# Attention and FFN block on eight cores: all of V as fp32 matmuls, V first in the queue, zero-point work moved into attention

### Which function is being tuned?

```python
x = x + cross_attention(layernorm(x), ctx)     # 32 query heads, 8 KV heads, d_k 128, rope on q and k, additive mask
x = x + ffn(layernorm(x))

# cross_attention, x and ctx 128x512 per core, fp32
q = rope(xn @ wq)        # wq 512x4096
k = rope(ctx @ wk)       # wk 512x1024
v = ctx @ wv             # wv 512x1024
out = softmax(q @ k.T / sqrt(128) + mask) @ v @ wo      # wo 4096x512

# ffn, int32 weights 0..15 with scales and zero points per group of 128 rows
w = (w_int - z) * s      # gate, up 512x1792; down 1792x512
y = (silu(xn @ gate) * (xn @ up)) @ down
```

### Which lines change?

All of V becomes whole: the second V chunk is no longer split, so the high and low parts of the turned ctx (cT_hi, cT_lo) go too. In the queue x and the rope tables move behind the second K chunk, the mask behind the first q chunk, the scale and zero-point rows behind the second q chunk, and the zero-point rows' way out to DRAM and back behind the second and fourth out-projection chunks. TensorE projects the first V chunk before it turns K and x, and turns the second half of K after the second V chunk. VectorE does the rope of the first K chunk before the layer norm of x, and the zero-point and scale work moves to cycles 0 and 1 of attention, on ScalarE to cycle 0.

```diff
-        self.whole = chunk.kind in ("k",) + FFN_KINDS or (chunk.kind, chunk.index) == ("v", 0)
+        self.whole = chunk.kind in ("k", "v") + FFN_KINDS
...
-                if c is CHUNK["k", 0]:
+                if c is CHUNK["k", 1]:
                     sp.dma_start(x_in[:, :], io["x"]).then_inc(s_x, 16)
                     for dst, src in ((cos_t, "cos"), (sin_t, "sin")):
                         sp.dma_start(dst[:, :], io[src]).then_inc(s_tables, 16)
-                if c is CHUNK["k", 1]:
+                if c is CHUNK["q", 0]:
+                    sp.dma_start(mask_t[:, :], io["mask"]).then_inc(s_mask, 16)
+                if c is CHUNK["q", 1]:
                     load_rows()
-                if c is CHUNK["v", 0]:
-                    sp.dma_start(mask_t[:, :], io["mask"]).then_inc(s_mask, 16)
-                if c is CHUNK["q", 2]:
+                if c is CHUNK["o", 1]:
                     zero_points_out()
-                if c is CHUNK["q", 4]:
+                if c is CHUNK["o", 3]:
                     zero_points_in()
...
-            nc.scalar.copy(cT_hi[:, :, :], ps[:, BANK_X, :].rearrange("p (t q) -> p t q", t=KT)).then_inc(s_c_hi, 1)
             seed_rstd(0)
-            zero_point_hi()
             x_hi()
-            scale_hi()
             keep_qT(0)
-            hi_pieces(CHUNK["v", 1].pieces)
+            keep_v(0)
+            hi_pieces(CHUNK["q", 0].pieces[:1])
             keep_qT(1)
-            keep_v(0)
-            hi_pieces(CHUNK["q", 0].pieces)
             keep_v(1)
+            hi_pieces(CHUNK["q", 0].pieces[1:])
             for t in CYCLES:
                 q, o = cycle_pieces(t)
+                if t == 0:
+                    zero_point_hi()
+                    scale_hi()
...
             dve.wait_ge(s_x, 16)
             statistics(0, x_in[:, :])
...
             rope(0)
+            normalise_x()
             rope(1)
             x_lo()
...
-            lo_pieces(CHUNK["v", 1].pieces + CHUNK["q", 0].pieces)
+            lo_pieces(CHUNK["q", 0].pieces)
             for t in CYCLES:
                 q, o = cycle_pieces(t)
+                if t == 0:
+                    zero_points()
+                if t == 1:
+                    zero_points_lo()
+                    scales_lo()
...
-                product(proj_bank(c) if kind == "k" else value_bank(c), CHUNK[kind, c], (cT_hi, cT_lo, cT),
+                product(proj_bank(c) if kind == "k" else value_bank(c), CHUNK[kind, c], (None, None, cT),
                         True, True)
...
             project_kv("k", 0)
             project_kv("k", 1)
+            project_kv("v", 0)
+            turn_roped(0)
             turn_x()
-            turn_roped(0)
-            project_kv("v", 0)
+            project_kv("v", 1)
             turn_roped(1)
-            project_kv("v", 1)
```

More of the change, by code:

```diff
@@ L193, in build @@
             cT = sb(a, "cT", [P, KT, SEQ])
-            cT_hi = sb(a, "cT_hi", [P, KT, SEQ], F32R)
-            cT_lo = sb(a, "cT_lo", [P, KT, SEQ], F32R)
             cos_t = sb(a, "cos_t", [P, DK])
@@ L254, in build @@
         s_hi, s_lo, s_lo_pool = sem("s_hi"), sem("s_lo"), sem("s_lo_pool")
-        s_ctxT, s_c_sb, s_c_hi, s_c_lo = sem("s_ctxT"), sem("s_c_sb"), sem("s_c_hi"), sem("s_c_lo")
+        s_ctxT, s_c_sb = sem("s_ctxT"), sem("s_c_sb")
         s_var, s_lnv, s_seed, s_chain = sem("s_var"), sem("s_lnv"), sem("s_seed"), sem("s_chain")
@@ L684, in _, with normalise_x @@
                                     ident[0:SCALE_PARTS, SCALE_LO:SCALE_PARTS], ALU.add).then_inc(s_pick, 1)
+            def normalise_x():
+                newton(0)
+                link(nc.vector.tensor_tensor(rstd[:, 0:1], rstd[:, 0:1], nt[:, 0:1], ALU.mult))
+                settle()
+                link(nc.vector.scalar_tensor_tensor(out=nmr[:, :], in0=mv[:, 0, 0:1], scalar=-1.0, in1=rstd[:, 0:1],
+                                                    op0=ALU.mult, op1=ALU.mult))
+                settle()
+                nc.vector.tensor_scalar(xn[:, :], x_in[:, :], rstd[:, 0:1], nmr[:, 0:1], ALU.mult, ALU.add
+                                        ).then_inc(s_xn, 1)
@@ new lines, in zero_points, with zero_points_lo, scales_lo @@
+            def zero_points():
+                dve.wait_ge(s_rows, 16 * ROW_LOADS)
+                nc.vector.tensor_tensor(zt[:, :], zt_z[:, :], zt[:, :], ALU.mult).then_inc(s_zmul, 1)
+            def zero_points_lo():
+                dve.wait_ge(s_zhi, 1)
+                nc.vector.tensor_tensor(zt_lo[:, :], zt[:, :], zt_hi[:, :].bitcast(F32), ALU.subtract
+                                        ).then_inc(s_zlo, 1)
+            def scales_lo():
+                dve.wait_ge(s_scale_hi, 1)
+                low = slice(SCALE_LO, SCALE_PARTS)
+                nc.vector.tensor_tensor(scale_hl[low, :], scales[low, :], scale_hl[low, :].bitcast(F32), ALU.subtract
+                                        ).then_inc(s_scale_lo, 1)
@@ L685, in _ @@
             dve.wait_ge(s_x, 16)
             statistics(0, x_in[:, :])
[L688 to L702, removed]
             rope(0)
+            normalise_x()
             rope(1)
             x_lo()
-            dve.wait_ge(s_zhi, 1)
-            nc.vector.tensor_tensor(zt_lo[:, :], zt[:, :], zt_hi[:, :].bitcast(F32), ALU.subtract).then_inc(s_zlo, 1)
@@ L869, in turn_x @@
                 pe.wait_ge(s_xn, 1)
-                pe.wait_ge(s_c_lo, 1)
+                pe.wait_ge(s_c_sb, 1)
                 turn(ps[:, BANK_X, :], lambda n: xn[:, n * P:(n + 1) * P], KT, s_xT)
```

### What did one profiled run look like?

The page is one execution under the profiler, slowest core; times in us unless marked ns, Lnnn a source line. Parts: engine busy times, 40 slices in busy tenths (PEclk is TensorE's granted clock), DMA queues, the critical chain, the costliest instruction groups (busy, mean ns, idle before and its releaser), DMA issues.

```text
span 166.2 us, 1882 instructions; the slowest of 8 cores (158.9 to 166.2 us)
## 1 busy us (share of the span) xinstructions
PE 145.8 (88%) x580; PEld 96.5 (58%) x580; DVE 114.3 (69%) x179; ACT 72.6 (44%) x151; POOL 61.5 (37%) x56
## 2 busy tenths in 40 slices
PE   5959289985795999999969998999989999999992
PEld 4613135753684786868646775786446666555540
DVE  1045915399999899999994475737686868677521
ACT  3200234964285999877461799703411111101100
POOL 8200000396509896969663459740000000000000
PEclk9999957999999999999996899999999999999999
DMA  5899999995899999999999866780686200000001
GB/s 163 142 322 281 305 299 330 348 288 121 215 349 226 329 328 392 264 275 332 314 324 309 298 198 138 216 264 19 161 281 179 79 0 0 0 0 0 0 0 63
DMA packets 14022, 33.87 MB, mean 204 GB/s; under 512 B 1514, under 2 KB 6698, under 8 KB 14000
## 3 DMA queue, kind: packets, MB, share of 16 engines
q1 hardware_dynamic: 13868, 33.63, 67.5%
q10 hardware_dynamic: 144, 0.13, 0.2%
HBM read 33.32 MB, written 0.43 MB: 203 GB/s over the span
## 4 chain that ended last, share of the span: by engine, by line
PE 46%; DVE 21%; issue 12%; DMA 8%; ACT 6%; SPq 4%; POOL 1%; DVEq 0%; ACTq 0%
PE ps L803 25%; DMA raw<-in_wv 8%; PE ps L852 6%; DVE w_lo L577 6%; DVE roped L645 5%; PE ps L924 3%; PE ps L864 3%; DVE roped L642 3%; PE ps L823 2%; ACT w_hi L408 2%; PE ps L816 2%; PE ps L829 2%; DVE probs L654 2%; DVE turned L636 2%; SPq L348 2%
## 5 line engine op out<-in xcount | busy, mean ns | idle before, releaser
L372 POOL TENSOR_TENSOR w_lo<-raw,w_hi 128x1024 fp32r<-128x1024 f32 x16 | 41.1, 2580 | 34.4 <-ACT w_hi L408 34.4
L577 DVE TENSOR_TENSOR w_lo<-raw,w_hi 128x1024 fp32r<-128x1024 f32 x18 | 29.9, 1663 | 10.4 <-ACT w_hi L408 10.4
L408 ACT CAST w_hi<-raw 128x1024 fp32r<-128x1024 f32 x34 | 34.2, 1047 | 6.4 <-DMA raw<-in_wv 4.1
L591 DVE TENSOR_TENSOR raw<-raw,ps 128x448 f32<-128x448 int32 (+1 forms) x46 | 28.4, 639 | 9.2 <-PE ps L852 9.0
L803 PE MATMUL ps<-raw,xT 128*128 128x448 f32 x64 | 29.1, 540 | 0.1
L852 PE MATMUL ps<-scale_hl,pick 110*128 110x448 f32 (+1 forms) x46 | 27.2, 609 | 0.7 <-ACT sg L521 0.5
L384 POOL TENSOR_SCALAR probs<-probs,recip 128x128 f32<-128x128 f32 x32 | 16.0, 517 | 13.2 <-DVE recip L663 13.2
L803 PE MATMUL ps<-raw,cT 128*128 128x512 f32 x24 | 14.7, 754 | 5.2 <-DMA raw<-in_wv 3.0
L803 PEld LDWEIGHTS ps<-raw,xT 128*128 128x128 f32 x64 | 12.1, 191 | 5.6 <-issue 4.7
L645 DVE TENSOR_TENSOR roped<-roped,turned 128x512 f32<-128x512 f32 x10 | 13.9, 1388 | 0.3
L803 PE MATMUL ps<-raw,hT 128*128 128x512 f32 x28 | 13.8, 592 | 0.0
(11 more groups left out here) (104 smaller groups left out, 198.8 us busy)
## 6 DMA issues: line engine op xcount, KB each, us to landing
raw<-in_wq SPq DMA_DIRECT2D x16, 512.0 KB, 16.8
raw<-in_wo SPq DMA_DIRECT2D x16, 512.0 KB, 19.4
raw<-in_gate_w SPq DMA_DIRECT2D x8, 448.0 KB, 11.1
raw<-in_up_w SPq DMA_DIRECT2D x8, 448.0 KB, 8.3
raw<-in_down_w SPq DMA_DIRECT2D x6, 512.0 KB, 4.2
raw<-in_wk SPq DMA_DIRECT2D x4, 512.0 KB, 8.4
raw<-in_wv SPq DMA_DIRECT2D x4, 512.0 KB, 13.5
raw<-in_down_w SPq DMA_DIRECT2D x2, 256.0 KB, 4.4
```

The source lines that it names most:

```text
L372: nc.gpsimd.tensor_tensor(split_of(w_lo, p), raw_of(p), split_of(w_hi, p).bitcast(F32), ALU.subtract).then_inc(s_lo_pool, 1)
L408: nc.scalar.copy(split_of(w_hi, p), raw_of(p)).then_inc(s_hi, 1)
L577: nc.vector.tensor_tensor(split_of(w_lo, p), raw_of(p), split_of(w_hi, p).bitcast(F32), ALU.subtract).then_inc(s_lo, 1)
L591: nc.vector.tensor_tensor(block, block.bitcast(I32), scale_bank(b), ALU.mult).then_inc(s_mul, 1)
```

### How long did it take before?

| | |
|---|---|
| time, median of 3 | 169.04 us (168.61 to 180.01) |
| profiled execution, slowest core | 168.15 us, span 166.2 us (core 2) |
| spans of the 8 cores | 158.9 to 166.2 us |
| busy, share of the span | PE 88%, DVE 69%, ACT 44%, POOL 37% |
| DMA | 33.87 MB, mean 204 GB/s |
| granted TensorE clock, core 2, 20 to 30 us | 0.66 (1.00 in the 10 us before and after) |
| queue waits for zp_down<-zt_lo (L332) | 7.3 us, once |
| ScalarE's w_hi waits for in_wq, after 20 us | 2.3 us, 2 times |

### Did it help?

Run time went up by 1.3%.

The changed kernel takes 169.84 us (median of 20 runs) against 168.49 us for the kernel before (20 runs): ratio 1.0126, 95% interval 1.009 to 1.0163. Seven of the 20 executions before and two of the 20 after took over 175 us, and as every ratio here leaves slow executions out, 1.0126 is more than the quotient of the two medians. The forecast was a gain of 2.1 us; the change costs about as much.

What follows compares the result with a forecast made beforehand. The prediction took weight arrival, then VectorE, as the bound where the change acts. Its terms, -2.5 - 1.3 + 1.1 + 1.1 - 0.5 = -2.1 us, turned 169.0 into 166.9 us, range 163.8 to 170.3 us.

Steps and rivals of the forecast that it cites:

- V would arrive 2.5 us earlier: First stage, DMA queue: with 0.35 MB of scale and zero-point rows no longer ahead of V, V arrives sooner, -2.5 us.
- the low clock go from half of the cores that had it (1.3 us): TensorE, V's first product: a shorter gap avoids the low clock, costing 2.6 us, on about half the affected cores, -1.3 us.
- The second V chunk as fp32 would cost 1.1 us: TensorE, second V chunk's product: about 4.1 us as fp32 in place of 3.0 us split, +1.1 us.
- The step that failed first: First stage: V's earlier arrival (-2.5 us) and the avoided low clock (-1.3 us) were counted in full toward the kernel's time.
- The step that made it a loss: VectorE, 40 to 60 us: 1.4 us of zero-point and scale work moves into the stretch it bounds, +1.1 us.
- The queue's wait would move behind more weights (0.5 us): DMA queue: its 7.3 us zero-point wait moves later, taking part of ScalarE's 2.3 us of q waits along, -0.5 us.
- The rival: First stage: V no earlier, low-clock fp32 matmuls delay K's transposes and q's casts; 172.6 us; over 2% slower given 0.12.

### Why was the prediction wrong?

The forecast was 166.9 us, 2.1 us faster, and the kernel became 1.26% slower. The main cause is where the zero-point and scale work was put. With that work moved ahead of the third q chunk, into a wait that both engines have anyway, and all else of the change kept, the ratio to the kernel before fell from 1.0126 to 0.9952 (to 1.0007 if no execution is left out), by 2.0 to 2.9 us. That takes the loss away. The forecast gain is missing for a second reason, the arrival of the third q chunk.

- **V would arrive 2.5 us earlier, and the low clock go from half of the cores that had it (1.3 us).** Right in kind, wrong in both sizes. V's product starts at 16.6 instead of 21.3 us (means over the 8 cores), 4.7 us earlier; the 0.35 MB of rows that left the place ahead of V, at the 250 to 300 KB per us that the prediction read, would make 1.2 to 1.4 us, so the 2.5 us had no working behind it. The product takes 3.74 instead of 4.68 us, 0.9 us less, and at most 4.1 us on any core, where four took 5.2 to 6.7 us before. With the rows put back ahead of V it started at 20.7 us again, so the rows did it. On the core where it took 6.67 us before, in a stretch of 10 us with a granted clock of 0.66, it now takes 3.76 us. Of TensorE's two levels, 1.2 and 2.4 GHz, the lower one had come in after its 3.0 us wait for V.
- **The second V chunk as fp32 would cost 1.1 us.** It takes 3.60 us in place of 3.0 us, 0.6 us more, and that does not show at the end. Where no rows stand ahead of V, and the zero-point work is in that wait, the kernel with fp32 V in its new place and the one with V as before lie at 0.9952 and 0.993, which cannot be told apart. The Trainium skill says in "FP8 and Floating Point Precision", section "TensorE Precision Notes", that true fp32 is four passes through the array. The trace agrees in direction and not in size: the split form has three products, four to three would be 1.33, and 3.60 to 3.0 us is 1.2.
- **The step that failed first: the gain of the start was carried to the end.** The sum added 2.5 and 1.3 us as if what follows V were bound by V. It was bound by the arrival of the third q chunk, which was cast at 35.5 us before and 35.7 us after. Up to 36 us the cores had received 9.66 MB before and 9.59 MB after (means), and the same transfers stand ahead of that chunk in both orders. The 4.0 us that q's first product had gained became waiting: ScalarE's waits for q weights went from 4.2 to 7.5 us a core. In a kernel that leaves out the load of the second V chunk (its product reads the first one's weights instead), 1 MB less ahead of q, the third q chunk was cast at 31.9 us and the time fell by 1.9% from the changed kernel's; so the arrival was a real bound there, not an idle wait.
- **The rows' delay was not taken away but moved.** They now stand directly ahead of the third q chunk, and there 5.9 us passed between the landing of the weights ahead of them and that of the chunk, 2.5 us before the change. With the rows put back ahead of V, and the rest of the change kept, it was 1.3 us and the chunk landed at 33.2 instead of 35.7 us. So it is not the bytes alone that held the chunk back. A kernel with the rows behind that chunk was not run.
- **The step that made it a loss: the moved work was counted by its busy time on VectorE alone, 1.1 us.** That term was right for VectorE: from the first group's maxima to the third's, cores at the full clock take 12.0 us in the four kernels measured with this work in cycles 0 and 1, and mostly 10.9 to 11.1 us in the four without it there. What it left out is the order of two engines. In cycle 0 ScalarE stands before the cast of zt and waits 2.8 us, on all eight cores, for a product that VectorE makes only behind a rope; with its two casts (1.0 us) this holds back the cast of the fourth q chunk from 39.0 us before the change to 42.1 us, and the first maxima from 44.5 to 45.7 us. With only ScalarE's casts moved behind those of q they came at 37.6 and 44.4 us, and the ratio fell from 1.0126 to 1.0074. The Trainium skill says in "PSUM — Partial Sum Buffer", section "Engine vs sequencer instructions", that the queues of ScalarE, VectorE and GpSimd are strict first in, first out. This case's trace agrees: on core 2 ScalarE was free at 39.4 us, the first half of the fourth q chunk had landed at 39.1 us, and its cast started at 43.05 us, behind the two zero-point casts that stand ahead of it in the program.
- **A low clock that the sum did not have.** Between the first and the third maxima the granted clock was 0.87 on six of the eight cores of the changed kernel, and these took 12.7 to 13.0 us where the two at full clock took 12.0 us. Before the change it was one core of eight, and with the zero-point work in the wait for the third q chunk also one. What brings the clock down there was not tested. How the loss divides between ScalarE's order, VectorE's work and this clock is not settled by the times, whose intervals overlap; that the place of this work makes the loss is, as moving it took 1.2 to 1.7% off.
- **The queue's wait would move behind more weights (0.5 us).** Two parts. The queue's own waits grew: before, it stood 2.4 us for the low part of the zero points and 7.3 us for its way out to DRAM (means), after it 10.2 and 1.9 us, as the subtraction now comes in cycle 1. The engines' waits at that point did go: before, ScalarE waited for q weights as late as 41 to 46 us on five cores, 0.7 to 2.7 us each, and after the change no engine waited for a transfer from 42 to 110 us. At 44 us 12.2 MB had landed in place of 11.2 MB. It gave no gain that can be seen; the first weighing of V came at 56.6 instead of 54.0 us.
- **The rival** named fp32 V holding back K's transposes and the casts of q at a low clock. It is not what happened in the changed kernel, where V came early. A kernel with all of the change except the zero-point part, the rows ahead of V again, comes near it: the first product of V took 6.75 us on core 2, and the first maxima came at 48.1 instead of 44.5 us. There ScalarE waited 5.1 to 9.6 us for the transposes of x, which stand behind that product.

### What carries over to other kernels?

When a stage starts earlier, look for the next arrival that its successors wait for, and for what stands ahead of it in both orders: if it lands when it did, the gain ends there. A small load that delays what is queued behind it still does so at its new place. Work that moves between stages costs more than its busy time when each engine runs its own program in order: write down, at the new place, what stands ahead of it on every engine that takes part, since a small cast that depends on another engine's long step holds up everything behind it. Small work of that sort belongs where both engines wait for the same transfer.

### What did the runs show of the hardware?

The 0.35 MB of scale and zero-point rows cost V far more than their bytes. In the kernel before, some 5.2 MB had landed when V's first product could start (mean of the cores), although only 3.6 MB stood in the queue up to and with its first half; in the changed kernel it was 3.9 MB for 3.3 MB. At the 0.3 MB per us of that stretch the bytes account for 1.2 us of the 4.7 us, so the rows delayed the landing of what was queued behind them, while later transfers went on.

The traces tell more of how. A transfer of weights is reported landed when its semaphore has had sixteen updates. On core 2 of the kernel before, fourteen of those for V's first half had come by 16.8 us and the last two at 21.3 us; on all eight cores the last two were 2.4 to 4.5 us behind the fourteenth, in the changed kernel 0.7 us at most. The two loads of scale rows (46 partitions) gave six updates together where two other loads give thirty-two, on core 2 the last of them at 20.2 us. This fits a scale load that two of the sixteen DMA engines carry, with the shares of the weights on those two behind it; it is an inference from these times, no run changed the shape of the rows. Ahead of the third q chunk the rows cost as much (a gap of 5.5 to 6.2 us in six kernels against 1.3 and 2.5 us), but there the updates are spread over several us, and the two late ones are not all of it.

The granted clock followed the wait: with V at 20.7 us (the zero-point rows ahead of it, all else as changed) the first V product took 5.3 us as a mean, in the six kernels with V at 16.5 to 17.9 us it took 3.6 to 3.8 us.
